# GpSimd issues a scatter and the gathers of the routed experts at TensorE's pace, not back to back

## The chip, the cores and the metric

One core of a Trainium2 chip runs the whole program. The metric is the device time of one execution in microseconds (us). Three timed runs of the kernel before gave 1521.6, 1522.82 and 1525.51 us; the median is 1522.82.

The engines' names here: TensorE (PE in the profile; PEld is its loading of weights), VectorE (DVE), ScalarE (ACT), GpSimd (POOL), SyncE (SP), which issues most DMAs.

## The reference

Four layers act on x, of 4 batches of 512 tokens with 256 features, each as x + f(layernorm(x)): a cross attention with one head and an MLP; a mixture of 8 experts; a cross attention with 16 heads of 64; a mixture of 64 small experts with two shared ones. The change lies in the second and reaches into the third:

```python
logits = flat @ gate_w.T + gate_b                 # 2048 tokens, 8 experts
vals, idx = jax.lax.top_k(logits, 2)
wts = jax.nn.softmax(vals, axis=-1)
t1 = jnp.einsum('td,efd->tef', flat, mlp1_w) + mlp1_b
act = _swiglu(t1, LIMIT)
y = jnp.einsum('tei,edi->ted', act, mlp2_w) + mlp2_b
sel = jnp.take_along_axis(y, idx[:, :, None], axis=1)
out = jnp.sum(sel * wts[:, :, None], axis=1).reshape(x.shape)
return x + out
```

## The kernel before, in words

**Sorted experts.** Each token needs two of eight experts. The kernel doesn't compute all eight: it sorts the tokens by expert. The 16 tiles of 128 tokens form two groups (GR = 2) of GT = 8 tiles. For each group VectorE works out, for each token and each of its two experts, a row number `e_at`. `scatter` (lines 1506 to 1511) has GpSimd write the normalised tokens `e_H` to those rows of a buffer `zs[g]` in HBM, with 16 indirect DMAs of 128 rows of 1 KB (8 tiles by 2 experts). The rows are padded so that each block of 128 rows has one expert: NB = 23 blocks to a group, 46 in all.

**The loop over blocks.** SyncE loads the blocks in chunks of four (`load_chunk`, lines 1079 to 1089). For block q TensorE transposes the rows (`turned`, line 1276, semaphore `t` counts the blocks turned), ScalarE copies the result (`e_zt`, line 1385), TensorE multiplies with the first weights of the block's expert (line 1292), VectorE and ScalarE compute the SwiGLU (lines 1684 to 1690 and 1406), TensorE turns the result back (1300), VectorE copies it (1698), TensorE multiplies with the second weights (1308), ScalarE copies the product to `e_y` (1411), and SyncE stores it in `ys[g]` in HBM (1112). The order is written out by hand: in step q of the loop TensorE turns block q + 3, does the first product of q + 2, turns q + 1 back and does the second product of q. So in step q the count `t` goes to q + 4. Other pieces of work are hung into the steps by `tick(q)` on each engine. The second group's places are ready in VectorE's step 9; its first chunk is loaded by SyncE in step 16, which waits until all 32 scatters have landed.

**Gathers.** `gather(b)` (lines 1157 to 1167) waits until all blocks of the batch's group are stored and has GpSimd fetch, for each token tile and each of the two experts, 128 rows of `ys`: eight indirect DMAs to a batch. VectorE's `combine` (line 1152) adds them, weighted, to `X`: batch 0 in steps 28 to 31, batch 1 in steps 33 to 38 of the block loop, batches 2 and 3 within the attention that follows. GpSimd works in this order (`mb_pool`, `w_pool`): first scatter, second scatter, low parts of the attention's first weights (`early_low`), gathers of batches 0 and 1, more low parts, masks of batch 0, gather of batch 2, masks of batch 1, gather of batch 3, the rest of the masks.

**The attention** (`w_pe` and its like on the other engines) goes through 32 units (a pair of heads, a batch) of four tiles. At step s TensorE does the scores of tile s + 2 (line 2565; `F["s"]` goes up by one for each of the two heads, so it is 2 (n + 1) after tile n), turns the softmax of tile s (line 2579) and does other work. VectorE in step s normalises tile s + 1 (2796, 2800), masks tile s + 2 (2791), and in some steps combines a gathered batch: batch 2 in steps 7 to 10, batch 3 in steps 19 to 22. Each pair of `combine`s of a batch stands behind that step's mask, and the first one waits for all eight gathers. SyncE loads the context of phase 2 behind a wait for the masks of batch 1 (`w_sync`), and ScalarE reads it in step 10.

Of the kernel before, what the change touches and what calls it, by code (L numbers as in the profile page):

```python
# [19 lines left out]
QT = S // P  # L20
# [52 lines left out]
def build_program(nc, x, ctxT, ctx, mask, cols, rows, l0_wqT, l0_wkT, l0_wv, l0_w1, l0_w2, gate_wT,  # L73
                  mlp1, mlp2, mlp1_bT, mlp2_b, l1_wp, router_w, l1_w1, l1_w2, l1_b2, out):
    with ExitStack() as ctx_all:
        def sem(name):
            return ctx_all.enter_context(nc.semaphore(name))
# [235 lines left out]
        def wait_past(eng, s, value):  # L313

            if isinstance(value, int) and value <= 0:
                return
            eng.wait_ge(s, value)
# [34 lines left out]
        def ln_rstd(pool, s, batches):  # L352
            cols_of = slice(batches[0] * QT, batches[-1] * QT + QT)
            pool.wait_ge(LN["ve"], s * B + batches[-1] + 1)
            pool.tensor_tensor(rs[:, cols_of], ve[:, cols_of], halfneg[:, cols_of], ALU.pow  # L355
                               ).then_inc(LN["rstd"], len(batches))
# [590 lines left out]
        def high_hidden(eng, F, mem, u, b, m, KTH, ready, source_unit=None):  # L947
            eng.wait_ge(ready, (u if source_unit is None else source_unit) * KTH + m + 1)
            wait_past(eng, F["y"], u - 1)
            if eng is nc.scalar:  # L950
                i = eng.activation(mem["h"][b % 2][0][:, m, :], mem["hf"][:, m, :], ACT.Copy)
            else:
                i = eng.tensor_copy(mem["h"][b % 2][0][:, m, :], mem["hf"][:, m, :])  # L953
            i.then_inc(F["h_hi"], 1)

        def low_hidden(eng, F, mem, u, b, m, KTH):
# [10 lines left out]
        SP_ = {k: sem("e_" + k) for k in ("w_in", "counted", "planned", "moved0", "moved1", "z_in0", "z_in1",  # L967
                                          "b_in", "pre", "t", "zt", "h", "swiglu", "sig", "ht", "ht_out", "y", "y_out",
                                          "stored0", "stored1", "stored2", "stored3")}
# [14 lines left out]
        def stored_until(eng, q):  # L984

            for i in range(NY):
                eng.wait_ge(SP_[f"stored{i}"], 16 * len(range(i, q, NY)))
# [18 lines left out]
        def early_in(n):  # L1006

            return [(k, which, i) for k, (which, i, at) in enumerate(EARLY) if at == n]
# [35 lines left out]
        def early_low(pool, k, which, i):  # L1044
            raw, into = early_places(which, i)
            pool.wait_ge(PF["hi"], k + 1)
            pool.tensor_tensor(into[1], raw, into[0].bitcast(F32), ALU.subtract).then_inc(PF["lo"], 1)
# [106 lines left out]
            if of[-1] == 2 * QT - 1:  # L1154
                dve.wait_ge(x_done[1], (b + 1) * 8)

        def gather(pool, b):

            stored_until(pool, (b // 2 + 1) * NB)
            if b == 3:  # L1160
                pool.wait_ge(x_done[1], 3 * 8)
            rows_of = e_rows(b)
            for k in range(2):
                for i in range(QT):
                    at = e_at[:, b // 2, k, b % 2 * QT + i:b % 2 * QT + i + 1]
                    pool.indirect_dma_start(rows_of[:, k, i, :], None, ys[b // 2][:, :],
                                            bass.IndirectOffsetOnAxis(ap=at, axis=0)).then_inc(SP_[f"moved{b % 2}"], 16)

        def e_rows(b):

            if b >= 2:
                return e_late[:, :, :, :]
            return e_H[:, b * 2 * QT:(b + 1) * 2 * QT, :].rearrange("p (k i) d -> p k i d", k=2)
# [332 lines left out]
        def scatter(pool, g, order):  # L1506
            pool.wait_ge(SP_["planned"], PLAN[g] + 11)
            pool.wait_ge(SP_[f"z_in{g}"], 16)
            for k, i in order:
                pool.indirect_dma_start(zs[g][:, :], bass.IndirectOffsetOnAxis(ap=e_at[:, g, k, i:i + 1], axis=0),  # L1510
                                        e_H[:, g * GT + i, :], None).then_inc(SP_["moved0"], 16)

        def mb_pool(pool):
            ALL = [(k, i) for i in range(GT) for k in range(2)]

            def both_rstd(b):
                pool.wait_ge(LN["ve"], B + b + 1)
                pool.tensor_tensor(rs2[:, :, :], ve2[:, :, :], halfneg[:, 0:2 * QT].rearrange("p (a i) -> p a i", a=2), ALU.pow
                                   ).then_inc(LN["rstd"], 1)

            def high(v, ms=range(4)):
                for m in ms:
                    high_hidden(pool, M, memM, v, v, m, 4, M["act"])

            high(0)
            high(1)
            high(2)
            for b in range(2):
                high(2 * b + 3, (0, 1))
                both_rstd(b)  # L1530
                high(2 * b + 3, (2, 3))
                high(2 * b + 4)
            scatter(pool, 0, ALL[0:6])
            both_rstd(2)
            scatter(pool, 0, ALL[6:])
            both_rstd(3)
            scatter(pool, 1, ALL)
            for q in range(0, 24):
                for k, which, i in early_in(q):
                    early_low(pool, k, which, i)  # L1540
            pool.wait_ge(SP_["moved0"], GR * 2 * GT * 16)
            gather(pool, 0)
            gather(pool, 1)
            ln_rstd(pool, 2, [0])
            for q in range(24, GR * NB):
                for k, which, i in early_in(q):
                    early_low(pool, k, which, i)
                if q == 34:
                    ln_rstd(pool, 2, [1])
# [270 lines left out]
        def d_first_pool(pool):  # L1820
            pool.wait_ge(DM["w_in"], 32)
            pool.tensor_copy(memD["w1"][0][0][:, :, :], memD["w1r"][:, :, :]).then_inc(DM["w1_hi"], 1)
            pool.tensor_copy(memD["w2"][0][0][:, :, :], memD["w2r"][:, :, :]).then_inc(DM["w2_hi"], 1)
            pool.wait_ge(DM["w1_hi"], 1)
            pool.tensor_tensor(memD["w1"][0][1][:, :, :], memD["w1r"][:, :, :], memD["w1"][0][0][:, :, :].bitcast(F32),
                               ALU.subtract).then_inc(DM["w_lo"], 1)
            pool.wait_ge(DM["w2_hi"], 1)
            pool.tensor_tensor(memD["w2"][0][1][:, :, :], memD["w2r"][:, :, :], memD["w2"][0][0][:, :, :].bitcast(F32),
                               ALU.subtract).then_inc(DM["w_lo"], 1)
# [247 lines left out]
        def add_bo(pool, b):  # L2077
            pool.wait_ge(LN["z"], (2 * B + b + 1) * QT)
            pool.tensor_tensor(X[:, b * QT:(b + 1) * QT, :], X[:, b * QT:(b + 1) * QT, :],
                               row("bo").unsqueeze(1).to_broadcast([P, QT, D]), ALU.add).then_inc(bo_added, 1)  # L2080
# [649 lines left out]
        def w_pool(pool, F):  # L2730

            def window_mask(b):
                pool.wait_ge(PF["mask_in"], 32 if b < 2 else 64)
                for i in range(QT):
                    pool.tensor_scalar(c_mw[:, b * QT + i, :], c_mu[b % 2][:, i, :], MASKED, None,
                                       ALU.mult).then_inc(F["mask"], 1)
            pool.wait_ge(SP_["y_out"], GR * NB)
            window_mask(0)
            pool.wait_ge(PF["lo"], len(EARLY))
            gather(pool, 2)  # L2740
            window_mask(1)
            ln_rstd(pool, 2, [2])
            gather(pool, 3)
            add_bo(pool, 2)
            window_mask(2)
            window_mask(3)
            ln_rstd(pool, 2, [3])
            add_bo(pool, 3)
            for b in range(B - 1):
                ln_rstd(pool, 3, [b])  # L2750
            pool.wait_ge(F["v"], 4 * PHASES)
            pool.wait_ge(F["u"], PG * (PHASES - 1))
            pool.wait_ge(F["k"], UNITS)
            d_first_pool(pool)
# [184 lines left out]
        @block.gpsimd  # L2939
        def _(pool):  # L2940
            pool.memset(halfneg[:, :], -0.5).then_inc(constants, 1)
            pool.memset(ident[:, :], 0.0).then_inc(constants, 1)
            pool.wait_ge(constants, 2)
            pool.affine_select(out=ident[:, :], in_=ident[:, :], compare_op=ALU.not_equal, fill=1.0, base=0,
                               pattern=[[-1, P]], channel_multiplier=1).then_inc(constants, 1)
            a_pool(pool)
            mb_pool(pool)
            for b in range(2):
                add_bo(pool, b)
            both_paths(pool, w_pool, g_pool)  # L2950
            ln_rstd(pool, 3, [B - 1])
            d_pool(pool)
# [79 lines left out]
```

## Time and profile before

| | |
|---|---|
| median of three runs | 1522.82 us |
| the profiled execution | 1526.01 us |
| its span, first to last instruction | 1524.3 us |
| TensorE (PE) busy | 1411.7 us, 93% |
| VectorE (DVE) busy | 1020.5 us, 67% |
| ScalarE (ACT) busy | 777.0 us, 51% |
| GpSimd (POOL) busy | 294.4 us, 19% |
| DMA of GpSimd's queue | 8.39 MB, 1.7% of the 16 engines' span |

All times of the trace are counted from the first instruction. An instruction's row has its start, its duration, engine, line, operation, what it writes and reads, how many were merged, and in brackets how long the engine had been idle and what ended that. TensorE's busy time counts pipelined matmuls whose ends are modelled. "issue" is idle time in which the engine waited for nothing that the profile shows; "remote" is a release by a semaphore's update that the profile could not put down to an instruction's end near it.

### The profile page before, as it was taken

How to read it: one execution, taken by the hardware profiler on the slowest of the kernel's cores; microseconds unless marked ns; L12 is line 12 of the kernel's file. 1: busy time of each engine (PE TensorE's matmuls, PEld its weight loads, DVE VectorE, ACT ScalarE, POOL GpSimd, SP SyncE). 2: the span in 40 equal slices, each digit the busy share in tenths (PEclk: the TensorE clock that was granted, in tenths of full speed). 3: DMA queues.
4: the chain of work that ended last, by engine and by line, in shares of the span. 5: the costliest groups of instructions: out<-in, count | busy, mean ns of one | idle time of the engine just before them, and what ended most of it. 6: DMA issues, size and time to landing. Idle time of an engine off the chain costs nothing.

```text
span 1524.3 us, 27410 instructions
## 1 busy us (share of the span) xinstructions
PE 1411.7 (93%) x9946; PEld 1119.7 (73%) x9946; DVE 1020.5 (67%) x2452; ACT 777.0 (51%) x1674; POOL 294.4 (19%) x331
## 2 busy tenths in 40 slices
PE   6899999989797979999999999988999999999998
PEld 5899988875354555666666666655889999999997
DVE  6767773656454757877667677884588667677753
ACT  4556663336474546667767677774352222322221
POOL 0000002250442241300000000021233232333321
PEclk9999999999998989999999999998999999999999
DMA  9322103034363110010000000001006645564341
GB/s 344 133 101 98 60 1 138 29 111 159 108 187 116 56 53 19 26 32 2 15 19 15 20 29 2 2 2 33 29 5 143 144 112 130 119 124 126 89 103 58
DMA packets 78479, 117.80 MB, mean 77 GB/s; under 512 B 7487, under 2 KB 51845, under 8 KB 77829
## 3 DMA queue, kind: packets, MB, share of 16 engines
q1 hardware_dynamic: 75269, 107.59, 25.3%
q0 software_dynamic: 3072, 8.39, 1.7%
q8 instruction: 83, 1.36, 0.4%
q14 instruction: 55, 0.45, 0.1%
HBM read 97.09 MB, written 18.87 MB: 76 GB/s over the span
## 4 chain that ended last, share of the span: by engine, by line
PE 50%; DVE 8%; issue 4%; ACT 3%; another core or an unknown queue 0%; DVEq 0%; POOL 0%; ACTq 0%
PE PS L68 12%; PE PS L70 12%; PE PS L69 12%; PE PS L2592 5%; PE PS L2565 4%; PE PS L2579 3%; DVE c_sm L2791 2%; PE PS L2607 2%; ACT c_pr L2678 2%; DVE c_pr L2800 1%; DVE c_u L2804 1%; ACT c_pt L2687 1%; DVE c_k L2769 1%; PE PS L1895 0%; DVE st L360 0%
## 5 line engine op out<-in xcount | busy, mean ns | idle before, releaser
L1968 ACT ACTIVATE d_hf<-PS,C 128x512 f32<-128x512 f32 x160 | 108.7, 689 | 265.7 <-PE PS L70 261.3
L2687 ACT ACTIVATE c_pt<-PS 100x512 f32<-100x512 f32 x256 | 138.9, 595 | 113.0 <-PE PS L2579 107.3
L953 POOL CAST d_h<-d_hf 128x512 fp32r<-128x512 f32 x160 | 127.9, 812 | 303.5 <-DVE d_hf L2050 248.4
L68 PE MATMUL PS<-d_w,d_h 128*128 128x256 f32 x640 | 182.2, 285 | 3.1 <-DVE d_h L958 1.7
L70 PE MATMUL PS<-d_w,d_h 128*128 128x256 f32 x640 | 179.8, 281 | 0.0
L69 PE MATMUL PS<-d_w,d_h 128*128 128x256 f32 x640 | 179.7, 281 | 0.0
L2678 ACT ACTIVATE c_pr<-c_sm,c_mn 128x400 f32<-128x400 f32 x256 | 158.6, 626 | 29.4 <-DVE c_mn L2791 25.5
L2791 DVE CUSTOM_DVE_ANT_0 c_sm<-PS,c_mw 128x400 f32<-128x400 f32 x256 | 136.0, 568 | 27.9 <-PE PS L2565 23.8
L958 DVE TENSOR_TENSOR d_h<-d_hf,d_h 128x512 fp32r<-128x512 f32 x160 | 131.8, 880 | 13.1 <-POOL d_h L953 13.1
L2050 DVE TENSOR_TENSOR d_hf<-d_hf,d_wb 128x512 f32<-128x512 f32 x128 | 89.8, 709 | 71.0 <-ACT d_hf L1968 69.7
L68 PE MATMUL PS<-ZT,d_w 128*128 128x512 f32 x320 | 126.5, 395 | 2.2 <-issue 2.2
L2565 PEld LDWEIGHTS PS<-c_k,c_q 64*128 64x128 f32 x768 | 63.2, 189 | 86.3 <-issue 51.7
L355 POOL TENSOR_TENSOR rs<-ve,halfneg 128x4 f32<-128x4 f32 x12 | 12.4, 1036 | 589.8 <-DVE ve L370 452.8
L69 PE MATMUL PS<-ZT,d_w 128*128 128x512 f32 x320 | 125.6, 393 | 0.0
L70 PE MATMUL PS<-ZT,d_w 128*128 128x512 f32 x320 | 125.1, 391 | 0.0
L68 PEld LDWEIGHTS PS<-d_w,d_h 128*128 128x128 f32 x640 | 120.1, 188 | 5.7 <-DVE d_h L958 2.1
L2592 PE MATMUL PS<-c_pt,c_v 100*64 100x512 f32 x512 | 124.0, 605 | 0.0
L69 PEld LDWEIGHTS PS<-d_w,d_h 128*128 128x128 f32 x640 | 122.6, 192 | 1.7
L70 PEld LDWEIGHTS PS<-d_w,d_h 128*128 128x128 f32 x640 | 120.1, 188 | 0.0
L2565 PE MATMUL PS<-c_k,c_q 64*128 64x400 f32 x768 | 107.0, 384 | 12.6 <-DVE c_mn L2791 9.5
L2800 DVE TENSOR_SCALAR c_pr<-c_pr,c_rl 128x400 f32<-128x400 f32 x256 | 107.4, 462 | 4.5
L1292 PE MATMUL PS<-e_w,e_zt 128*128 x184 | 92.8, 629 | 5.0 <-issue 2.8
(304 smaller groups left out, 3141.1 us busy)
## 6 DMA issues: line engine op xcount, KB each, us to landing
d_wb<-wscratch SPq DMA_DIRECT2D x64, 512.0 KB, 7.3
a_cT<-ctxT SPq DMA_DIRECT2D x4, 1601.0 KB, 8.8
a_raw_nat<-ctx SPq DMA_DIRECT2D x4, 1536.0 KB
zs<-e_zero SPq DMA_DIRECT2D x2, 2944.0 KB
ys<-e_y SPq DMA_DIRECT2D x46, 128.0 KB
d_w1r<-l_w SPq DMA_DIRECT2D x10, 512.0 KB, 4.1
d_w2r<-l_w SPq DMA_DIRECT2D x10, 512.0 KB, 5.1
e_z<-zs SPq DMA_DIRECT2D x9, 512.0 KB
```

Of the source, the lines that this page charges most:

```text
L68: pe.matmul(out, w[0], x[0], start=first, stop=False)
L69: pe.matmul(out, w[0], x[1], start=False, stop=False)
L70: return pe.matmul(out, w[1], x[0], start=False, stop=last)
L953: i = eng.tensor_copy(mem["h"][b % 2][0][:, m, :], mem["hf"][:, m, :])
L958: eng.tensor_tensor(mem["h"][b % 2][1][:, m, :], mem["hf"][:, m, :], mem["h"][b % 2][0][:, m, :].bitcast(F32), ALU.subtract).then_inc(F["h ...
L1968: act.activation(memD["hf"][:, m, :], PS[:, m, :], ACT.Silu, bias=C[:, b1 + g * 4 + m:b1 + g * 4 + m + 1]).then_inc(DM["act"], 1)
L2565: last = pe.matmul(PS[:, BS + h, 0:WIN], c_q[u % 2][a][hs, i * P:(i + 1) * P], c_k[u % 2][c][hs, :], start=n == 0, stop=n == 2)
L2592: last = pe.matmul(PS[h * DH:(h + 1) * DH, BU, :], c_v[ph % 2][0:KW, t, p * P + h * DH:p * P + (h + 1) * DH], c_pt[u % 2][0:KW, h, t, :], ...
L2678: act.activation(c_pr[s % 3][h][:, :], c_sm[h][:, :], ACT.Exp, bias=c_mn[:, s % 4, h:h + 1], scale=-1.0, accum_out=c_l[:, s % 4, h:h + 1]) ...
L2687: act.activation(c_pt[u % 2][0:KW, :, :, i * P + r * DH:i * P + (r + 1) * DH].rearrange("p h t q -> p (h t) q"), PS[0:KW, BT + r, :].rearr ...
L2791: dve.tensor_tensor_reduce(c_sm[h][:, :], PS[:, BS + h, 0:WIN], c_mw[:, b * QT + i, :], 1.0, BIG, ALU.add, ALU.min, c_mn[:, s % 4, h:h + 1 ...
L2800: dve.tensor_scalar(p[:, :], p[:, :], c_rl[:, s % 4, h:h + 1], None, ALU.mult).then_inc(F["norm"], 1)
```

## The change

`gather` gets a semaphore and a function that gives the count to wait for ahead of each DMA. `scatter` of group 1 waits for `t`, the number of blocks turned: 14 + n // 2 ahead of the n-th of its 16 DMAs, so two per block. The gathers of batches 0 and 1 wait for t at 27 + n // 2 and 31 + n // 2 (n from 0 to 7 in each). Those of batch 2 wait for the attention's scores, `F["s"]`, at 2 n, which is one DMA per tile; those of batch 3 wait for 38 + n, two per tile. The first scatter and the general path (`g_pool`) are not changed.

```diff
-        def gather(pool, b):
+        def gather(pool, b, pace=None, at_least=lambda n: 0):
...
             for k in range(2):
                 for i in range(QT):
+                    if pace:
+                        wait_past(pool, pace, at_least(k * QT + i))
                     at = e_at[:, b // 2, k, b % 2 * QT + i:b % 2 * QT + i + 1]
                     pool.indirect_dma_start(rows_of[:, k, i, :], None, ys[b // 2][:, :],
...
         def scatter(pool, g, order):
             pool.wait_ge(SP_["planned"], PLAN[g] + 11)
             pool.wait_ge(SP_[f"z_in{g}"], 16)
-            for k, i in order:
+            for n, (k, i) in enumerate(order):
+                if g == 1:
+                    pool.wait_ge(SP_["t"], 14 + n // 2)
                 pool.indirect_dma_start(zs[g][:, :], bass.IndirectOffsetOnAxis(ap=e_at[:, g, k, i:i + 1], axis=0),
...
             pool.wait_ge(SP_["moved0"], GR * 2 * GT * 16)
-            gather(pool, 0)
-            gather(pool, 1)
+            gather(pool, 0, SP_["t"], lambda n: 27 + n // 2)
+            gather(pool, 1, SP_["t"], lambda n: 31 + n // 2)
...
-            gather(pool, 2)
+            gather(pool, 2, F["s"], lambda n: 2 * n)
             window_mask(1)
             ln_rstd(pool, 2, [2])
-            gather(pool, 3)
+            gather(pool, 3, F["s"], lambda n: 38 + n)
```

## Rows read from the trace of the kernel before

**Rows 1.** Indirect DMAs by tile: duration ns min/median/max, first and last start us; a small load's landing

```profile
L1510 POOL DMA_INDIRECT zs<-e_H,e_at x32: 956/960/1489, 317.8 to 411.1; - x32
...
L1166 POOL DMA_INDIRECT e_H<-ys,e_at x16: 942/946/994, 448.8 to 467.6; - x16
...
L1166 POOL DMA_INDIRECT e_late<-ys,e_at x16: 940/945/1092, 537.8 to 610.6; - x16
...
DMA to landing us min/median/max: 2.0/2.0/2.0
```

**Rows 2.** Windows: length, then PE, PEld, DVE, ACT, POOL busy us (instructions), PEclk, DMA share, GB/s

```profile
317.00:341.00 24.00, 21.89 (x159) 19.36 (x157) 12.67 (x37) 9.20 (x16) 18.59 (x17) 1.00 0.24 83
392.00:412.00 20.00, 11.53 (x46) 6.50 (x45) 5.71 (x19) 6.19 (x16) 15.37 (x16) 0.91 0.42 141
...
449.00:469.00 20.00, 11.48 (x43) 6.41 (x42) 5.13 (x13) 6.08 (x15) 15.02 (x16) 0.94 0.57 183
```

**Rows 3.** Timeline of GpSimd: last issue of the first scatter, first two of the second

```profile
339.91 0.96 POOL L1510 DMA_INDIRECT zs<-e_H,e_at  x1 [0.30 <-issue]
...
392.06 1.04 POOL L1510 DMA_INDIRECT zs<-e_H,e_at  x1 [44.33 <-DVE e_at L1658]
393.40 0.97 POOL L1510 DMA_INDIRECT zs<-e_H,e_at  x1 [0.30 <-issue]
```

**Rows 4.** Timeline of TensorE: transposes that open a block (15th, 16th, 21st, 29th, 30th, 34th, 35th)

```profile
393.03 0.38 PE L1276 MATMUL PS<-ident,e_z 128*128 128x128 f32 x2
...
396.28 0.44 PE L1276 MATMUL PS<-ident,e_z 128*128 128x128 f32 x2
...
425.01 0.41 PE L1276 MATMUL PS<-ident,e_z 128*128 128x128 f32 x2
...
451.40 0.38 PE L1276 MATMUL PS<-ident,e_z 128*128 128x128 f32 x2
...
454.42 0.38 PE L1276 MATMUL PS<-ident,e_z 128*128 128x128 f32 x2
...
481.18 0.38 PE L1276 MATMUL PS<-ident,e_z 128*128 128x128 f32 x2
...
484.20 0.38 PE L1276 MATMUL PS<-ident,e_z 128*128 128x128 f32 x2
```

**Rows 5.** Timelines: TensorE's last logits matmul, ScalarE's late reads; then VectorE's waits, 392 to 485

```profile
338.50 0.40 PE L70 MATMUL PS<-ZT,b_gate 128*8 128x512 f32 x1
...
342.47 0.68 ACT L1360 ACTIVATE b_lt<-PS,C 8x512 f32<-8x512 f32 x1 [5.12 <-remote]
...
399.16 0.38 ACT L1385 ACTIVATE e_zt<-PS 128x256 f32<-128x256 f32 x1 [1.48 <-remote]
...
458.10 0.38 ACT L1385 ACTIVATE e_zt<-PS 128x256 f32<-128x256 f32 x1 [1.26 <-remote]
...
DVE e_hf L1684 <- remote: 26.5, 4, 10.7
```

**Rows 6.** Timeline of TensorE: scores of the attention's tiles 2, 6, 10, 14, 18 and 22

```profile
546.14 0.81 PE L2565 MATMUL PS<-c_k,c_q 64*128 64x400 f32 x6 [1.64 <-issue]
...
566.19 0.81 PE L2565 MATMUL PS<-c_k,c_q 64*128 64x400 f32 x6
...
580.28 0.82 PE L2565 MATMUL PS<-c_k,c_q 64*128 64x400 f32 x6
...
596.17 0.81 PE L2565 MATMUL PS<-c_k,c_q 64*128 64x400 f32 x6
...
616.00 0.81 PE L2565 MATMUL PS<-c_k,c_q 64*128 64x400 f32 x6
...
632.25 0.81 PE L2565 MATMUL PS<-c_k,c_q 64*128 64x400 f32 x6
```

**Rows 7.** Timeline of VectorE: its first combine of batch 3; and the window 630 to 650

```profile
631.51 0.87 DVE L1152 SCALAR_TENSOR_TENSOR X<-e_late,e_wk,X 128x256 f32<-128x256 f32 x2
...
630.00:650.00 20.00, 19.40 (x177) 13.28 (x176) 19.41 (x59) 14.64 (x37) 5.95 (x5) 1.00 0.20 61
```

## The prediction, made before the change was run

> **What bounds the kernel now.** After the page's span and busy shares I read all indirect DMAs by tile [rows 1], then a table of windows over each burst of them [rows 2], then the timelines of GpSimd, of TensorE and of the engines that wait for TensorE [rows 3 to 5], and last the attention's tiles [rows 6, 7]. [Rows 1]: the 64 indirect DMAs are issued in about 0.95 us each, and they come in bursts: 32 scatters (16 from 317.8 us to 339.9, 16 from 392.1 to 411.1), 16 gathers from 448.8 to 467.6, and 16 in the attention from 537.8 to 610.6. Within a burst they follow each other every (411.1 - 392.06) / 15 = 1.27 us.
>
> [Rows 2] show what stands beside them. In 392 to 412, and again in 449 to 469, TensorE is busy for 11.5 of 20 us, VectorE for 5 to 6 and ScalarE for 6. Nobody is the bound there: all three compute engines are idle together. The first scatter (317 to 341) is different: TensorE is busy for 21.9 of 24 us.
>
> [Rows 4] give the size of it. Each pair of transposes on line 1276 opens one block of the experts. The pace without GpSimd's DMAs is 484.20 - 481.18 = 3.02 us; with a small extra piece it is 396.28 - 393.03 = 3.25. From 393.03 to 425.01 there are six blocks in 31.98 us: 12.5 to 13.9 us more than six blocks need. I take 13. From 451.40 to 481.18 there are five blocks in 29.78 us, 14.7 us too much. Both sums contain some matmuls at a lower clock after the idle time (granted share 0.91 and 0.94 in the windows of [rows 2]).
>
> What stalls is seen in [rows 5]. The transposes of 396.28 end at 396.72; ScalarE, with nothing else to wait for, copies their result at 399.16, 2.4 us later. Those of 454.42 end at 454.80 and are taken at 458.10, 3.3 us later. In the first scatter the last matmul of the logits ends at 338.50 + 0.40 = 338.90, and ScalarE takes it at 342.47, 3.6 us later, when the last scatter had been issued at 339.91 [rows 3]. VectorE alone waited 26.5 us, in four waits, for an e_hf whose matmuls were over. So while GpSimd issues such DMAs back to back, what TensorE has finished reaches the waiting engines microseconds late. The onset matters: the first late transposes end 4.7 us into the second scatter, after four issues, and 6.0 us into the gathers, after nearly five. In the first scatter TensorE is busy nearly throughout, and the lateness that I find is at its end. A few issues cost nothing; a train of them does.
>
> In the attention, four tiles take 580.28 - 566.19 = 14.1 us, 15.9 (to 596.17) and 16.25 (616.00 to 632.25), but 20.05 around the gathers of 537.8 (546.14 to 566.19) and 19.8 around those that end at 610.6 (596.17 to 616.00) [rows 6]. The second is 3.8 us over its neighbours. The first is up to 6 over, of which I count 4, since it is also the attention's start.
>
> Sum of what the bursts cost: 13 + 14.7 + 4 + 3.8 = 35.5 us.
>
> **The change part by part.** No instruction that works is added or removed, and no byte. The issues of the second scatter and of all gathers, 48 of 64, get a wait ahead of them (one of them, with the value 0, gets none); a wait that is met is a sequencer's step in the 0.30 us between issues [rows 3], hidden since GpSimd has nothing else on the path. The first scatter keeps its form.
>
> Second scatter: two may go per turned block. The places are ready at 392.06, when 14 blocks have been turned; the 15th is turned at 393.4 and the 16th at 396.7 [rows 4]. The first four issues thus run as before, to 392.06 + 4 x 1.27 = 397.1, and the first lateness, 2.4 us, stays. From there the wait closes a loop: it asks for TensorE's own count, so if TensorE's news is late, GpSimd stops and the train ends. A pair takes 2.5 us of a 3.02 us block. I leave 4 us in place of 13 (the 2.4 and one smaller one): gain 9. From both sides: 0 if 2.5 us of issues in 3.02 stall as a train does, 13 if all goes.
>
> Who waits for the scatter: SyncE, at the load of the second group's first chunk, in step 16 of its loop. The last pair goes at the 21st turn, five blocks after the 16th, near 412 in a run without stalls, and has landed by 412 + 2.5 + 2.0 (the landing in [rows 1]) = 416.5. That chunk is needed for the 24th turn, near 421, and takes some 3 us: covered by 1.5. Behind the scatter on GpSimd stand the low parts of the attention's weights; SyncE holds later loads and block stores for them, and ScalarE may wait for a load there. I charge 1 us, between 0 and 2.
>
> Gathers of batches 0 and 1: the first issue waits for the 23rd block's store as before, 448.8, about one block after its new condition (27 turned). The first six issues are therefore untouched, to 456.4; the seventh asks for the 30th turn, whose news came at 458.1 and not 454.8. There GpSimd pauses. Kept: these 3.3 us and one more lateness of some 2.4; gain 14.7 - 5.7 = 9, between 0 and 14.7. Their readers: batch 0 must be there at VectorE's step 28, and its last pair goes at the 30th turn, in step 26; batch 1 at step 33, last pair at the 34th turn, in step 30. Even with 2.5 us of issue and 2.0 of landing each has a block or more left: no cost.
>
> Gathers of batch 2: one per tile, so no train at all; gain 3 of 4, between 0 and 6. The last goes with tile 6 (566.19 now), and VectorE wants them in step 7, between tile 9's and tile 10's scores (580.28 now): covered. The mask of batch 1, and behind it on SyncE the context of phase 2, move from right behind the burst to right behind tile 6; that context is used in step 10, after 580.28: covered too.
>
> Gathers of batch 3: two per tile from tile 18 on; gain 3 of 3.8, between 0 and 3.8. But here a new wait arises. The eighth asks for a count of 45, which is the first half of tile 22's scores, 632.25 now [rows 6]. VectorE wants all eight at 631.51 [rows 7]. So VectorE stands until 632.9 + 0.95 + 2.0 = 635.9, or 634.9 if landing counts from the issue's start: 3.4 to 4.4 us. VectorE is busy for 19.4 of the 20 us from 630 to 650 [rows 7], so it can't make this up, and TensorE's next scores queue behind its next mask. I charge 3, between 0 and 4.4.
>
> A rule on the port speaks against the change too. In [rows 1] the median issue of a scatter is 0.96 us but the longest is 1.49, so one can be drawn out. The Trainium skill (SBUF — State Buffer, the box on the "DVE blocks DMA" trap) says that GpSimd can't write its descriptors while VectorE runs a two-port operation such as an fp32 copy within SBUF. By the row I keep 0.95 us for the eighth gather of batch 3, which is to be issued beside a busy VectorE; by the rule it would come nearer to the 1.49 of the longest, and the sum would be 0.5 us worse.
>
> **Sum**: 9 + 9 + 3 + 3 - 1 - 3 = 20 us less. The profiled execution took 1526.0 us (span 1524.3), so it would come to 1506.0; it lies 3.2 us above the median of the runs, 1522.8, and that median goes to 1502.8, by 1.3%.
>
> **The rivals.**
> (a) The lateness goes almost wholly, since the loop through TensorE's count stops every train at once: 35.5 - 4 = 31.5 us, 1491. For it: the onset only after four to five issues. Against: the first four and six issues stay as they are.
> (b) The toll belongs to each issue, not to the train: (13 + 14.7) / 32 = 0.87 us each, paid wherever it stands; or a pair in each 3.02 us block is still a train. Then the change does nothing that can be measured, 1519 to 1526. For it: the pair fills 84% of the block. Against: the first issues of both bursts are free, and so is most of the first scatter.
> (c) Slower: the place is VectorE's first read of batch 3's gathers, at 631.5. If the stalls give back less than the 4.4 us of this wait and the 2 us at the loads of the weights, the wait is what remains: with nothing given back, 1522.8 + 6.4 = 1529. It decides below a recovery of 6.4 us. For it: VectorE at 19.4 of 20 us. Against: [rows 4], where 13 and 14.7 us are lost beside nothing else but these issues.
>
> **How the numbers follow.** Forecast 0.60, (a) 0.19, (b) 0.12, (c) 0.09. The forecast's own bounds are a gain of 8 to 28 us, 1495 to 1515. With most of (a) and the better half of (b) the range is 1487 to 1520. A measurement of this kernel can tell 0.3%, 4.6 us, from no change. Faster by more than that: 0.60 + 0.19 = 0.79; within it 0.12; slower 0.09.
>
> **What would show it.** From the 15th to the 21st turn and from the 29th to the 34th, line 1276's transposes should come every 3.1 to 4 us, where now the means are 5.3 and 6.0 us [rows 4]; the early gathers should show pauses after the sixth; VectorE's 26.5 us of late e_hf [rows 5] should shrink to some 8. Before VectorE's first combine of batch 3 a wait of 3 to 4 us should appear, released by a DMA. The prediction is wrong if blocks still take over 4.5 us each while pairs are issued (then the pair is itself the train), or if GpSimd pauses and the stall goes on through its pauses.

## The result and the profile after

The median of the changed kernel is 1501.46 us (1498.43 to 1504.8, 6 runs) against 1522.2 us (1519.52 to 1525.51, 6 runs) of the kernel before on the same chip: a ratio of 0.9864, 95% interval 0.9846 to 0.9882, so 20.7 us less. The profiled execution took 1499.53 us; with it and one further execution of 1507.07 us, which the six leave out, the median of eight is the same. Lines stand two to four lower than before: the turn of a block is L1278, the scatter L1514, the gathers L1168, the scores L2569.

The span and the mean granted clock of TensorE (1524.3 and 0.977 before):

```profile
core 0: 1497.8 us, clock 0.986
```

Windows over the second scatter and over the gathers of batches 0 and 1, the same columns as [rows 2]:

```profile
391.00:416.00 25.00, 22.32 (x86) 13.15 (x85) 12.28 (x37) 16.01 (x38) 15.48 (x17) 0.97 0.62 197
441.00:464.00 23.00, 21.01 (x81) 12.31 (x80) 13.10 (x34) 13.65 (x35) 14.40 (x15) 1.00 0.63 193
```

GpSimd issues all 16 scatters in the first and 15 of the 16 gathers in the second (the first one starts at 439.78), and its busy time is close to that of before. But TensorE is busy for 22.3 of 25 and 21.0 of 23 us, where [rows 2] had 11.5 of 20 twice. GpSimd's timeline shows where its trains are cut:

```profile
391.20 1.04 POOL L1514 DMA_INDIRECT zs<-e_H,e_at  x1 [44.03 <-DVE e_at L1662]
...
397.13 0.96 POOL L1514 DMA_INDIRECT zs<-e_H,e_at  x1 [1.08 <-PE PS L1278]
...
409.16 0.95 POOL L1514 DMA_INDIRECT zs<-e_H,e_at  x1 [1.27 <-PE PS L1278]
...
413.69 0.96 POOL L1514 DMA_INDIRECT zs<-e_H,e_at  x1 [2.32 <-PE PS L1278]
...
439.78 0.99 POOL L1168 DMA_INDIRECT e_H<-ys,e_at  x1 [1.08 <-DMA ys<-e_y]
...
448.69 0.95 POOL L1168 DMA_INDIRECT e_H<-ys,e_at  x1 [0.30 <-issue]
452.01 0.94 POOL L1168 DMA_INDIRECT e_H<-ys,e_at  x1 [2.38 <-remote]
...
460.90 1.06 POOL L1168 DMA_INDIRECT e_H<-ys,e_at  x1 [1.69 <-PE PS L1278]
```

The scatter goes in groups of four, four, four, two and two, with 1.1 to 2.3 us of waiting for TensorE between them; the gathers go eight, six and two. So a closed train of four was allowed each time, not of two. TensorE's turns (15th, 16th, 21st, 23rd, 29th, 35th), in the manner of [rows 4]:

```profile
392.17 0.38 PE L1278 MATMUL PS<-ident,e_z 128*128 128x128 f32 x2
...
395.42 0.44 PE L1278 MATMUL PS<-ident,e_z 128*128 128x128 f32 x2
...
413.00 0.41 PE L1278 MATMUL PS<-ident,e_z 128*128 128x128 f32 x2 [2.13 <-ACT e_zt L1387]
...
422.22 0.38 PE L1278 MATMUL PS<-ident,e_z 128*128 128x128 f32 x2
...
441.54 0.38 PE L1278 MATMUL PS<-ident,e_z 128*128 128x128 f32 x2
...
462.40 0.38 PE L1278 MATMUL PS<-ident,e_z 128*128 128x128 f32 x2
```

From the 15th to the 21st it takes 20.83 us, 3.5 a block (5.3 before); from the 29th to the 35th 20.86, 3.5 a block, where it took 32.8. VectorE's list of waits from 391 to 463 us answers to the last of [rows 5]: of 26.5 us of late e_hf one wait of 1.1 is left as "remote", and 6.3 as "issue".

```profile
DVE e_hf L1688 <- PE PS L1294: 15.6, 13, 3.1
DVE e_hf L1688 <- issue: 6.3, 6, 1.5
...
DVE e_hf L1688 <- remote: 1.1, 1, 1.1
```

That it was the news of TensorE's results that came late, and not the work, can be seen in the kernel before:

```profile
399.69 0.41 PE L1276 MATMUL PS<-ident,e_z 128*128 128x128 f32 x2 [0.17 <-issue]
...
404.34 1.10 PE L1308 MATMUL PS<-e_w,e_ht 128*128 x4
...
411.32 0.37 ACT L1385 ACTIVATE e_zt<-PS 128x256 f32<-128x256 f32 x1
```

The 17th turn's modelled end is 400.10, and TensorE has begun three later groups of matmuls by 404.34. But the trace records the turn's update of `t` only at 410.51, 10.4 us after that end, and ScalarE takes the result at 411.32. After the 27th turn, outside the bursts, the update follows the end by 0.01 us.

Two new waits appear. The first is in the timeline of ScalarE and TensorE, at the 21st turn:

```profile
411.53 1.06 ACT L1042 ACTIVATE c_wv<-c_wv_raw 128x1024 fp32r<-128x1024 f32 x1 [1.78 <-DMA c_wv_raw<-l_wp]
412.49 0.36 ACT L1387 ACTIVATE e_zt<-PS 128x256 f32<-128x256 f32 x1
...
413.96 3.27 PE L1294 MATMUL PS<-e_w,e_zt 128*128 x4 [0.55 <-ACT PS L1403]
```

ScalarE stands 1.78 us for the attention's first weights, with e_zt behind it; TensorE then waits 2.13 us for e_zt at the 21st turn, and its next four matmuls take 3.27 us in place of 1.88; the granted clock is 0.50, the lower of its two levels (1.2 GHz), from 414.6 to 417.8. The second is in the attention. TensorE's scores of tiles 2, 6, 14, 18, 22 and 23, in the manner of [rows 6]:

```profile
524.22 0.82 PE L2569 MATMUL PS<-c_k,c_q 64*128 64x400 f32 x6 [1.27 <-DVE c_mn L2795]
...
541.61 0.81 PE L2569 MATMUL PS<-c_k,c_q 64*128 64x400 f32 x6
...
571.55 0.81 PE L2569 MATMUL PS<-c_k,c_q 64*128 64x400 f32 x6
...
586.19 0.81 PE L2569 MATMUL PS<-c_k,c_q 64*128 64x400 f32 x6
...
601.03 0.80 PE L2569 MATMUL PS<-c_k,c_q 64*128 64x400 f32 x6
613.57 1.37 PE L2569 MATMUL PS<-c_k,c_q 64*128 64x400 f32 x6
```

Four tiles from 14 to 18 now take 14.64 us, not 19.83. But the one step from tile 22 to 23 takes 12.54 us (4.61 before). VectorE's timeline there, to be held against [rows 7]:

```profile
604.93 1.84 DVE L1152 SCALAR_TENSOR_TENSOR X<-e_late,e_wk,X 128x256 f32<-128x256 f32 x2 [4.69 <-DMA e_late<-ys,e_at]
...
606.88 2.29 DVE L2804 TENSOR_SCALAR c_pr<-c_pr,c_rl 128x400 f32<-128x400 f32 x2
```

and what stands on GpSimd, and on TensorE behind VectorE:

```profile
602.11 0.94 POOL L1168 DMA_INDIRECT e_late<-ys,e_at  x1 [1.66 <-PE PS L2569]
603.07 2.36 POOL L2083 TENSOR_TENSOR X<-X,R 128x1024 f32<-128x1024 f32 x1
605.39 10.22 POOL L2739 TENSOR_SCALAR c_mw<-c_mu 128x400 bf16<-128x400 uint8 x8
```

```profile
610.79 0.72 PE L68 MATMUL PS<-c_wv,c_c 128*100 128x512 f32 x1 [6.89 <-DVE c_k L2773]
```

The wait for the eighth gather is 4.69 us. It then costs more than itself: the combine now comes beside GpSimd's addition and first mask and takes 1.84 us, the next c_pr beside masks and takes 2.29 us. In the kernel before they took 0.87 and 1.02 us, and there masks ran on GpSimd too (one after another from 627.36 to 635.95), so masks alone don't draw them out; what decides it is not shown. TensorE idles 6.89 us and starts again with matmuls of 0.63 us, then scores of 1.37 for 0.81: the granted clock is 0.50, again 1.2 GHz, from 609.1 to 615.8. The Trainium skill (SBUF — State Buffer, the section on its two separate sides) says that VectorE and GpSimd share a port pair that one of them holds for a whole instruction. The trace agrees in one place and not in another: the first of the two c_pr takes 1.70 us and ends 0.60 us after the mask beside which it began (606.78 to 607.98), but in the kernel before the one at 632.69 took 0.43 us in the middle of a mask.

**Where the 26.5 us of the two spans went.** Stages by the starts of the same matmuls: turns 15 to 20 gained 13.2, turns 20 to 23 lost 4.1, turns 29 to 35 gained 11.9, tiles 0 to 6 gained 3.0, 14 to 18 gained 5.2, 18 to 26 lost 7.2 (1.4 - 7.9 - 0.7). That is 22.0. The other 4.5 lie where nothing was changed, most of them after tile 50. Stages there differ between the executions below though their code is the same: tiles 46 to 56 take about 39.7 or about 41.2 us (with no train of extra DMAs there), and from tile 66 to the end it is 714 to 721 us. The change's own share is what the medians show, 20.7.

### The profile page after: what moved, and what is told of

The parts are those of the page before. It is cut to its first block, busy times and chain, and to the rows that moved or that the text cites. A ratio compares the mean times of both kernels' runs of the same rounds, so it can differ in the third digit from the quotient of the medians.

```text
span 1497.8 us, 27412 instructions
## 1 busy us (share of the span) xinstructions
PE 1401.9 (94%) x9946; PEld 1116.0 (75%) x9946; DVE 1017.3 (68%) x2452; ACT 777.3 (52%) x1674; POOL 294.6 (20%) x331
## 3 DMA queue, kind: packets, MB, share of 16 engines
q8 instruction: 83, 1.36, 0.4%
## 4 chain that ended last, share of the span: by engine, by line
PE 52%; DVE 7%; issue 3%; ACT 3%; DMA 0%; DVEq 0%; POOL 0%; ACTq 0%
PE PS L68 12%; PE PS L69 12%; PE PS L70 12%; PE PS L2596 5%; PE PS L2569 5%; PE PS L2583 3%; PE PS L2611 2%; DVE c_sm L2795 2%; ACT c_pr L2682 2%; DVE c_pr L2804 1%; DVE c_u L2808 1%; DVE c_k L2773 1%; ACT c_pt L2691 0%; PE PS L1899 0%; DVE st L360 0%
## 5 line engine op out<-in xcount | busy, mean ns | idle before, releaser
L2795 DVE CUSTOM_DVE_ANT_0 c_sm<-PS,c_mw 128x400 f32<-128x400 f32 x256 | 136.0, 569 | 28.0 <-PE PS L2569 23.2
L2569 PEld LDWEIGHTS PS<-c_k,c_q 64*128 64x128 f32 x768 | 62.5, 187 | 83.9 <-issue 49.9
L2569 PE MATMUL PS<-c_k,c_q 64*128 64x400 f32 x768 | 105.8, 381 | 10.5 <-DVE c_mn L2795 8.9
```

Source lines behind the costliest of these rows:

```text
L2569: last = pe.matmul(PS[:, BS + h, 0:WIN], c_q[u % 2][a][hs, i * P:(i + 1) * P], c_k[u % 2][c][hs, :], start=n == 0, stop=n == 2)
L2795: dve.tensor_tensor_reduce(c_sm[h][:, :], PS[:, BS + h, 0:WIN], c_mw[:, b * QT + i, :], 1.0, BIG, ALU.add, ALU.min, c_mn[:, s % 4, h:h + 1 ...
```

## The experiments

One table serves all: the length of stages in each profiled execution, in us, between the starts of the same turns (t) and score tiles (s). The last three columns are where extra DMAs were put.

| kernel | t15-20 | t20-23 | t29-35 | s0-6 | s14-18 | s18-22 | s22-26 | s36-46 | s46-56 | s56-66 |
|---|---|---|---|---|---|---|---|---|---|---|
| before | 28.7 | 10.4 | 32.8 | 28.7 | 19.8 | 16.2 | 15.6 | 37.5 | 41.2 | 39.3 |
| changed | 15.5 | 14.5 | 20.9 | 25.7 | 14.6 | 14.8 | 24.2 | 37.5 | 39.7 | 39.4 |
| x1_scatter_only | 16.1 | 15.0 | 33.2 | 26.8 | 20.9 | 16.1 | 15.7 | 37.5 | 39.7 | 39.3 |
| x2_gather01_only | 29.6 | 10.4 | 22.6 | 27.4 | 22.5 | 16.1 | 15.6 | 37.5 | 41.1 | 39.3 |
| x3_gather23_only | 29.8 | 10.6 | 33.8 | 25.6 | 14.7 | 14.8 | 24.2 | 37.5 | 39.7 | 39.3 |
| x4_gather3_early | 17.5 | 14.4 | 21.0 | 25.7 | 21.6 | 16.1 | 15.6 | 37.5 | 39.7 | 39.3 |
| o1_open_loop | 21.5 | 12.1 | 25.9 | 25.9 | 14.7 | 14.8 | 24.4 | 37.5 | 39.6 | 39.3 |
| d1_trains | 17.6 | 14.3 | 22.0 | 25.6 | 14.7 | 14.8 | 24.2 | 39.7 | 46.9 | 53.9 |
| d2_one_per_tile | 17.5 | 14.4 | 23.6 | 26.6 | 14.7 | 14.8 | 24.0 | 37.5 | 41.3 | 39.4 |
| y1_gather3_at_32 | 15.5 | 14.3 | 19.5 | 26.7 | 14.7 | 16.2 | 15.7 | 37.5 | 41.2 | 39.3 |
| y3_weights_step_16 | 15.9 | 13.4 | 19.5 | 25.7 | 14.7 | 16.2 | 15.6 | 37.5 | 39.6 | 39.3 |
| y4_weights_each_later | 15.9 | 11.8 | 23.2 | 26.7 | 14.6 | 16.2 | 15.6 | 37.5 | 41.2 | 39.3 |
| e1_narrow_direct_sync | 17.5 | 15.3 | 20.1 | 26.7 | 14.6 | 14.9 | 24.2 | 53.8 | 39.7 | 39.3 |
| e2_pairs_threes_fours | 16.1 | 13.4 | 21.7 | 26.7 | 14.7 | 14.8 | 24.0 | 37.5 | 45.1 | 48.7 |

**The three parts of the change, each alone.** x1 takes the wait out of all gathers, x2 out of the scatter and of gathers 2 and 3, x3 out of the scatter and of gathers 0 and 1. Such as x1:

```
-            gather(pool, 0, SP_["t"], lambda n: 27 + n // 2)
+            gather(pool, 0)
```

Expected of x1: 

> Only the second scatter is paced; all gathers go back to back as before. If trains of issues cost (my theory), the blocks from the 15th to the 23rd turn take 30 us as in the changed kernel and not 39, and the gathers keep their loss of about 15 us: 1513 us, 9 less than before. If the toll belongs to each issue, the parts can't be told apart by place and the loss of the scatter comes back elsewhere: over 1518.

Expected of x2: 

> Only the gathers of batches 0 and 1 are paced. Theory of the trains: from the 29th to the 35th turn 21 us and not 33, the scatter keeps its 13 us of loss: 1510 us, 12 less than before. Toll per issue: over 1518.

Expected of x3: 

> Only the attention's gathers are paced. Theory: 3 us won around batch 2, 6 us won around batch 3 and 8 us lost in VectorE's wait for the eighth gather of batch 3: 1521 us, no change that can be measured. If the new wait is covered and costs nothing: 1513.

Measured: x1 1515.15 us, ratio 0.9937 (0.9916 to 0.9958); x2 1514.74, 0.9929 (0.9908 to 0.9949); x3 1524.92, 1.0006 (0.9991 to 1.0022); before 1524.37. The gains add up: 0.63 + 0.71 - 0.06 = 1.28% against 1.36% for all. The loss at turns 20 to 23 comes with the paced scatter alone (15.0 in x1, 10.4 and 10.6 in x2 and x3), that at tile 22 with the gathers of batch 3 alone (24.2 in x3, 15.7 in x1, 15.6 in x2). The attention's half of the change is thus worth nothing in all: it gains 8 us of stalls and gives back 7 to 8 at tile 22.

**Batch 3's gathers due earlier.** x4 makes them due ten counts sooner.

```
-            gather(pool, 3, F["s"], lambda n: 38 + n)
+            gather(pool, 3, F["s"], lambda n: 28 + n)
```

Expected: 

> All paced as in the changed kernel, but batch 3's gathers ask for counts 28 to 35 and not 38 to 45, five tiles earlier. If the wait of VectorE for the eighth gather (4.7 us in the changed kernel's trace) and what follows from it cost 8 us, the step from the scores of tile 22 to those of tile 23 falls from 12.5 to 4.6 us and the kernel takes 1493 us. If that step is long because of the masks or for another reason, nothing changes: 1501.

Measured: 1500.49 us, 0.9853 (0.9831 to 0.9874): no better than the changed kernel. GpSimd's timeline in x4 says why:

```profile
579.64 1.04 POOL L355 TENSOR_TENSOR rs<-ve,halfneg 128x4 f32<-128x4 f32 x1 [27.19 <-DVE ve L370]
580.88 1.07 POOL L1168 DMA_INDIRECT e_late<-ys,e_at  x1 [0.19 <-issue]
...
588.64 0.94 POOL L1168 DMA_INDIRECT e_late<-ys,e_at  x1 [0.30 <-issue]
591.41 0.95 POOL L1168 DMA_INDIRECT e_late<-ys,e_at  x1 [1.82 <-remote]
```

The gathers stand behind a step of layer norm that waits for VectorE until 579.6. By then the counts had passed, the waits held nothing, and seven issues went in one train: tiles 14 to 18 took 21.6 us again, and the 8 us saved at tile 22 were lost there. A count that has passed paces nothing. Hence y1, with 32 + n in the same line.

Expected: 

> The changed kernel with one edit: batch 3's gathers wait for counts 32 + n of the score matmuls, not 38 + n, so they are due three turns (about 10 us) sooner. GpSimd comes to them at about 580 us of the span; at that time the count stands near 33, so one or two issues go at once and the rest one for each two counts' worth of TensorE's work. My theory (the pacing itself is what gains, and 38 + n was only too late): score tiles 14 to 18 stay near 14.7 us and tiles 22 to 23 fall from 12.5 to 4.6 us, VectorE's wait for the last gather goes, and the time is 7 to 8 us below the changed kernel's: near 1493. Rival (counts come in twos, so two issues go together, or the first four bunch): tiles 14 to 18 take 17 to 20 us, and the time stays at 1497 to 1501.

Measured: 1496.95 us (1493.1 to 1501.0), 0.9813 (0.9793 to 0.9832), an interval that doesn't touch the changed kernel's; the ratios differ by 0.5%, 7.8 us, and the stages by 7.2 (tiles 14 to 26: 46.5 for 53.7). GpSimd's timeline in y1:

```profile
580.75 1.07 POOL L1168 DMA_INDIRECT e_late<-ys,e_at  x1 [1.11 <-PE PS L2569]
583.25 0.95 POOL L1168 DMA_INDIRECT e_late<-ys,e_at  x1 [1.43 <-PE PS L2569]
584.51 0.94 POOL L1168 DMA_INDIRECT e_late<-ys,e_at  x1 [0.31 <-issue]
...
594.45 0.94 POOL L1168 DMA_INDIRECT e_late<-ys,e_at  x1 [2.07 <-PE PS L2569]
```

Ones and pairs, each held by TensorE, the last at 594.45, and no wait at tile 22. The rival (that pairs bunch and cost) is out.

**Is it the loop, or only the pauses?** o1 replaces the counts of the scatter and of gathers 0 and 1 by two small memsets after each pair, so pairs go every 2.8 to 3.0 us, whatever TensorE does.

```
-                    pool.wait_ge(SP_["t"], 14 + n // 2)
+                if g == 1 and n and n % 2 == 0:
+                    pause(pool)
```

Expected: 

> The second scatter and the gathers of batches 0 and 1 ask for no count of TensorE: in place of that GpSimd clears a small tile twice after each pair of issues, which stretches the pair to about 3 us. If the mean rate alone decides (two issues in 3 us drain, a train does not), this is as fast as the changed kernel, 1501 us. If it is the closed loop, by which GpSimd stops when TensorE's news is late, much of the stall comes back: 1508 to 1520.

Measured: 1513.13 us against 1527.29, 0.991 (0.9875 to 0.9944). Turns 15 to 20 take 21.5 us and 29 to 35 take 25.9: pauses alone bring back about half of the first stage's gain and 7 of 12 us of the second's. The count brings more, though its mean rate is not much lower (first to last issue 23.8 and 22.5 us, here 21.4 and 21.1): it lets go only when TensorE's news has come. Rate and loop are not fully told apart, as o1's pairs mostly come a little faster than a block's 3.02 us.

**What does an issue cost?** Both kernels add the same 28 scatters of constant rows to the changed kernel, late in the attention, where GpSimd has no other work; d1 in trains of 4, 8 and 16, d2 one to a tile. Their extra rows overwrite sorted rows that nobody reads again.

```
+            for tile, count, g in ((40, 4, 0), (50, 8, 0), (60, 16, 1)):
+                for n in range(count):
+                    if n == 0:
+                        pool.wait_ge(F["s"], 2 * tile + 2)
...
+                    pool.indirect_dma_start(zs[g][:, :], ...
```

In d2 the wait stands before every issue, for 2 * tile + 2 + 2 * n.

Expected of d1: 

> The changed kernel with 28 more scatters in the attention, of a constant row into rows of zs that nobody reads any more: back to back, 4 of them from tile 40 on, 8 from tile 50, 16 from tile 60. Theory of the trains: 4 cost nothing; 8 cost 2 to 4 us; 16 cost 8 to 14 us, with TensorE's results late by several us from the fifth issue on: 1512 to 1518. Toll per issue: 0.6 to 0.9 us for each of the 28 wherever it stands, 17 to 25 us in all, a seventh of it at the train of 4. If the stalls of before came from the data that depended on the gathers, these cost nothing: 1501.

Expected of d2: 

> The same 28 scatters, one per tile of the attention. Theory of the trains: no cost, 1501 us. Toll per issue: as much as with the trains, 17 to 25 us more.

Measured: d1 1528.4 us, 1.0009 (0.9988 to 1.003); d2 1505.95, 0.9864 (0.983 to 0.9899), the changed kernel's own ratio. The same 28 DMAs cost nothing at one to a tile and 22 us in trains. By stages the train of 4 costs 2.2 us, that of 8 costs 5.6 to 7.2, that of 16 some 14.5. A train of n is n x 1.27 us long: 5.1, 10.2 and 20.3. So a train's length less its cost is only 3 to 6 us of TensorE's work, whatever the length. The train of 4 costs its 2.2 us at tile 42, whose scores begin at 690.72, after the last of the four issues (688.90). That it costs anything is a miss of mine. A window of d1 just after the train of 8 began shows the loss (columns as in [rows 2]):

```profile
730.00:745.00 15.00, 10.55 (x68) 5.57 (x69) 6.27 (x20) 6.62 (x16) 3.48 (x4) 0.77 0.11 41
```

**How close may they stand?** e2 adds two scatters to a tile (16 in all), three (15) and four (16).

```
+            for tile, per_tile, tiles in ((36, 2, 8), (46, 3, 5), (56, 4, 4)):
```

Expected: 

> The changed kernel with extra indirect scatters of whole rows at the pace of the score tiles: two to a tile for 8 tiles from tile 36, three to a tile for 5 from tile 46, four to a tile for 4 from tile 56. One to a tile cost nothing in the run before, a train of 4 some 2.3 us, of 8 6 to 7 us. If what costs is how close they stand, the toll grows with the number per tile: pairs under 1 us in all, threes 1 to 3 us, fours 5 to 9 us. If each issue beyond the first has its 0.6 to 0.9 us, pairs cost 5 to 7 us, threes 6 to 9 us, fours 7 to 11 us. If only the mean rate counts (as a queue that is emptied at some rate), pairs and threes cost nothing and fours little.

Measured once, 1520.81 us. Tiles 36 to 46 take 37.5 us as ever: eight pairs cost nothing. Tiles 46 to 51 take 23.65 for 19.77 (3.9 us), tiles 56 to 60 24.77 for 15.38 (9.4 us). GpSimd's timeline shows that threes did not stay threes:

```profile
708.24 0.97 POOL L2762 DMA_INDIRECT zs<-R,e_at  x1 [0.31 <-issue]
710.28 0.96 POOL L2762 DMA_INDIRECT zs<-R,e_at  x1 [1.08 <-PE PS L2570]
...
716.61 0.96 POOL L2762 DMA_INDIRECT zs<-R,e_at  x1 [0.31 <-issue]
719.26 0.96 POOL L2762 DMA_INDIRECT zs<-R,e_at  x1 [1.68 <-remote]
```

From 710.28 six went in one train: three issues (3.8 us) are longer than the shorter tiles (3.06 us), so the next count has come before they are out. So it was with the fours (5.1 us): eleven of them went as one train, which began late because the second of them also waits until the scatters sent earlier have landed. The loop holds only where a group is shorter than the work that it is counted by.

**Descriptors, bytes or the queue?** e1 adds three trains of 16: scatters of rows of a quarter of the bytes, direct DMAs of 128 x 256 from GpSimd, and the same from SyncE.

```
+                pool.indirect_dma_start(zs[0][:, :], ... R[:, 0:64], None).then_inc(spare, 16)
...
+                pool.dma_start(zs[1][n * P:(n + 1) * P, :], R[:, 0:D]).then_inc(spare, 16)
...
+                sp.dma_start(ys[0][n * P:(n + 1) * P, :], R[:, 0:D]).then_inc(A["w_in"], 16)
```

Expected: 

> The changed kernel with three trains of extra DMAs, each of 16 and each started by one count of the score matmuls in a stretch where GpSimd does nothing else: from score tile 36, 16 indirect scatters of rows of 64 numbers (256 bytes, a quarter of a row of D... of what the scatters of the kernel move); from tile 46, 16 direct DMAs of 128 x D from GpSimd's queue; from tile 57, 16 direct DMAs of 128 x D from SyncE's queue. In the run with whole rows a train of 16 indirect scatters cost 14 us. If the toll is of the descriptors that GpSimd writes, the narrow rows cost the same 10 to 14 us, and the direct ones from GpSimd less, those from SyncE nothing. If it is of the bytes in flight, the narrow ones cost under 4 us and both direct trains cost like the wide ones. If it is of GpSimd's queue whatever is in it, the first two cost 10 to 14 us and SyncE's nothing.

Measured once, 1518.5 us. The narrow train costs 16.3 us (tiles 36 to 46: 53.8 for 37.5), no less than whole rows; the other two cost nothing (39.7 and 39.3). Windows of e1 over the first and the second train:

```profile
669.00:690.00 21.00, 12.96 (x102) 8.77 (x100) 6.88 (x21) 7.12 (x18) 15.49 (x16) 0.80 0.08 24
723.00:733.00 10.00, 10.00 (x100) 6.14 (x96) 7.42 (x24) 6.96 (x19) 8.66 (x16) 1.00 0.57 197
```

The narrow train moves 24 GB/s, with the DMA engines busy for 8%, and TensorE drops to 12.96 of 21 us. The direct train moves 197 GB/s at 57%, and TensorE stays full. So it is neither the bytes nor GpSimd's queue as such but something in the indirect form. What in it, its issue or the handling of its indices, these runs don't say.

**The new wait at the weights.** y3 is y1 with ScalarE's and GpSimd's first piece (c_wv) in step 16; y4 moves all eight pieces of steps 15 to 22 by one step. In both, SyncE's load of c_wv stays in step 14. ScalarE writes the rounded part of a piece, which is called its split here, ahead of GpSimd's low part.

```
-        EARLY = [("wv", 0, 15), ("ctx", 0, 16), ("qk", 0, 17), ...
+        EARLY = [("wv", 0, 16), ("ctx", 0, 16), ("qk", 0, 17), ...   (y3)
+        EARLY = [("wv", 0, 16), ("ctx", 0, 17), ("qk", 0, 18), ...   (y4)
```

Expected of y3: 

> y1_gather3_at_32 with one more edit: ScalarE and GpSimd turn to the early weights of the attention (c_wv) in step 16 and not 15, while SyncE still loads them in step 14. Theory: the 1.8 us that ScalarE waits for that load in the changed kernel, with TensorE's 2.1 us behind it at turn 21, goes; turns 20 to 23 take 2 to 3 us less, and the time is 2 to 3 us below that of y1_gather3_at_32. Rival: TensorE is then held at the same place by something else (the gates' sums), turns 15 to 23 stay at 30 us, and the time is that of y1_gather3_at_32 within 0.5 us.

Expected of y4: 

> y1_gather3_at_32 with the eight early pieces of the attention's weights and context that ScalarE and GpSimd take in steps 15 to 22 each taken one step later (16 to 23), SyncE's load of the first (c_wv) left in step 14. In y3_weights_step_16, where only the first piece was moved, its split at 415.96 (1.04 us) ran straight into that of the next piece at 417.30 (0.87 us), with e_zt behind both, so that turns 20 to 23 still took 13.4 us against 14.3. Theory: with the pieces one step apart and the first one's load in place, no split holds e_zt by more than its own 1.1 us; turns 20 to 23 take 10 to 11.5 us, turns 15 to 23 26.5 to 28 us, and the time is 2 to 4 us below y1_gather3_at_32, at a ratio near 0.979 to 0.980 to the kernel before. Rival: the last of the second scatter's issues (four back to back) are what keeps TensorE late there; turns 15 to 23 stay above 29 us and the ratio is that of y3_weights_step_16 or higher.

Measured: y3 1493.03 us, 0.9795 (0.9775 to 0.9815); y4 1495.74, 0.9803 (0.9774 to 0.9831), beside y1's 0.9813 (0.9793 to 0.9832). The intervals overlap: neither is shown to beat y1, and y4 is not shown to differ from y3. In y3 the 1.78 us wait is gone, but turns 20 to 23 only fall from 14.3 to 13.4 us, since two splits now stand in a row ahead of e_zt:

```profile
415.96 1.04 ACT L1042 ACTIVATE c_wv<-c_wv_raw 128x1024 fp32r<-128x1024 f32 x1
417.30 0.87 ACT L1042 ACTIVATE c_c<-c_cr 128x800 fp32r<-128x800 f32 x1 [0.30 <-issue]
418.08 0.37 ACT L1387 ACTIVATE e_zt<-PS 128x256 f32<-128x256 f32 x1
```

In y4 they fall to 11.8, a little over the 10 to 11.5 that I gave, and near the 10.4 of before. ScalarE's timeline in y4 has e_zt right behind one split:

```profile
416.31 1.04 ACT L1042 ACTIVATE c_wv<-c_wv_raw 128x1024 fp32r<-128x1024 f32 x1
417.26 0.36 ACT L1387 ACTIVATE e_zt<-PS 128x256 f32<-128x256 f32 x1
```

But this execution took 23.2 us in turns 29 to 35, where y1 and y3 took 19.5. The ten executions whose gathers 0 and 1 are paced by the count spread from 19.5 to 23.6 there, so a gain of 2 us elsewhere drowns in it.

## Why the prediction was right, and which of its steps were not

The total was forecast at 20 us and came out at 20.7. Two groups of terms missed, in opposite directions.

- **That trains of indirect DMAs hold up TensorE's news, and a loop through its count ends them**: the first half is shown by the kernels with one part each and by d1 against d2. Of the loop, o1 shows that it brings more than pauses at nearly its rate; whether it is the loop or the remaining difference in rate stays open.
- **"A few issues cost nothing; a train of them does"**: half right. One and two to a block or tile cost nothing; four in a row cost 2.2 us in d1. In the second scatter groups of four went without holding up the blocks: the 15th to 20th turns come every 3.0 to 3.25 us.
- **Second scatter, 9 of 13**: mis-sized. The first four issues were to keep a lateness of 2.4 us and another. The pause at 396.04 came before it arose, and turns 15 to 20 gained 13.2. To the 21st turn, the prediction's own bound, it is 31.98 - 20.83 = 11.2, since the wait at the weights takes 2.0 back there.
- **The weights behind the scatter, 1 us (0 to 2)**: mis-sized, 4.1. I had the place (ScalarE's wait for a load, 1.78 us), but not what follows: 2.13 us on TensorE, a block at half the clock, and the splits running in turn into the blocks that now come sooner. In y4's one traced execution 2.5 us of it went with the pieces' places (14.3 to 11.8), but y4's time is not shown to be below y1's.
- **Gathers 0 and 1, 9 of 14.7**: 11.9. Eight, not six, went back to back, and yet less lateness was left than the 5.7 I kept.
- **Gathers of batch 2, 3 us**: 3.0. **Of batch 3, 3 of 3.8**: 5.2.
- **VectorE's wait for the eighth gather, 3.4 to 4.4 us, charged at 3**: the wait is 4.69, at the predicted instruction and released by a DMA, but its cost 7.2. The terms left out are VectorE's drawn-out combine and c_pr (0.97 and 1.27 us more than before) and TensorE's half clock after 6.89 us of idling. y1 removes the wait and gets the 7.2 back.
- **The eighth gather's issue drawn out to 1.49 us by the rule on the port**: it took 0.94, and the longest of the 16 in the attention 1.24. The row's value held.
- **Rival (a), nearly all lateness goes**: on the stalls it was the right one. They gave back 13.2 + 11.9 + 3.0 + 5.2 = 33.3 of 35.5 us; the forecast had 24. New waits took 4.1 + 7.2 = 11.3 back; the forecast had 4. The stalls' gain was forecast 9.3 us too low and the new waits 7.3 us too low: that 22.0 and 20 are so close is luck. Rival (b) fell with d2 and e2. Rival (c) had its place right, but its wait was far from deciding the sign.

## What to carry to other kernels

Indirect DMAs from GpSimd are to be spread one or two at a time over the work of the engines that they disturb, by a wait on a count of that work; a group must be shorter than the work per count, and the count must not have passed when GpSimd gets there. Where the last of them is read soon, the due count is set from its reader backwards: six counts sooner was worth 7 us here, ten counts sooner nothing. A new wait on an engine costs its own length and then the restart of what stood behind it, here 4.7 us of waiting and 7.2 us of time.

## What the runs showed of the hardware

- Back to back (0.96 us each, 1.27 apart), GpSimd's indirect DMAs hold up the hand-over of TensorE's results, by 10.4 us for the 17th turn in the kernel before. Twenty-eight of them cost 22 us in trains of 4, 8 and 16, and nothing at one to a tile of 3.7 us.
- It does not depend on the bytes: rows of 256 bytes cost 16.3 us for 16, whole rows of four times that some 14.5.
- Sixteen direct DMAs from GpSimd, issued in 8.66 us at 197 GB/s, and sixteen from SyncE cost nothing. The cause inside the indirect form stays open.
